# Two-half transformer layer on one core: three x buffers, spread loads, pace 1.3, and a softmax with one wide exponential

### Which function is being tuned?

```python
def attention(queries, keys, values):            # 16 heads of 32, S = 77 keys
    q, k, v = queries @ Wq.T + bq, keys @ Wk.T + bk, values @ Wv.T + bv
    scores = einsum('blhe,bshe->bhls', q, k)
    attn = softmax(scores * 32 ** -0.5, axis=-1)
    return einsum('bhls,bshe->blhe', attn, v) @ Wo.T + bo

def ffn(h):                                      # MLP of 2048, and 2048 experts of one row each
    q = (h @ Wq).reshape(b, t, 2, 4, 64)
    sim = einsum('btphn,hkpn->pbthk', q, keys)
    sc, ix = top_k(sim, 8)                       # two halves, 64 keys each
    scores, pk = top_k(all 8 x 8 sums of sc, 8)  # 8 of 64, per head
    idx = expert numbers of pk
    w = silu(h . down_embed[idx]) * softmax(scores)
    return silu(h @ Wg + bg) * (h @ Wu + bu) @ Wd + bd + sum(w * up_embed[idx])

x = x + attention(layernorm(x), ctx, ctx)
x = x + ffn(layernorm(x))
```

### What was edited?

`x` gets a third buffer. Its loads, four of 256 KB, are issued one per block ahead of the tile that needs them, and so are the stores; before, the four loads were issued together, behind a wait for the stores of two tiles before. The planes of weights are issued in the retrieval of the tile before. `BEGIN` goes from 30 to 22, `RATE` from 1.2 to 1.3, and some costs are changed. In the softmax VectorE subtracts each head's maximum and writes the scores to SBUF, ScalarE takes one exponential over 1232 elements per 128 tokens, and VectorE sums. Tile 0's preparation is spread over its scores, its second norm goes token group by token group, and block 0's first weights are split ahead of its `sim` pieces. The retrieval's `cand`, `picked` and `part` share one buffer.

```diff
-BEGIN = 30
+BEGIN = 22
-COST = {"load": 0.2, ... "flip": 1.4, "q": 1.6, "pause": 1.2, "score": 1.0, "soft": 1.8, ...}
+COST = {... "flip": 1.9, "q": 1.6, "pause": 1.8, "score": 1.0, "soft": 2.8, ...}
-RATE, FIRST_RATE = 1.2, 1.7
+RATE, FIRST_RATE = 1.3, 1.7
...
-            def load(i):
-                if i > 1:
-                    sp.wait_ge(out_out[i % 2], 16 * TT * (i // 2))
-                for t in range(TT):
-                    sp.dma_start(xt[i % 2][:, t, :], x_v[i][:, t, :]).then_inc(x_in[i % 2], 16)
-                ... (planes keys and vals, or wq)
+            def load_x(i, t):
+                if i > 2:
+                    sp.wait_ge(out_out[i % 3], 16 * TT * (i // 3))
+                sp.dma_start(xt[i % 3][:, t, :], x_v[i][:, t, :]).then_inc(x_in[i % 3], 16)
+            def retrieve(i, t, j):
+                if i + 1 < NST and j == 0 and t < 2:
+                    ... (t == 0: keys or wq of tile i + 1; t == 1: vals or wo)
...
-                        if n % NB == 3 and i:
-                            store(sp, i - 1)
+                        if 3 <= n % NB < 3 + TT and i:
+                            store(i - 1, n % NB - 3)
+                        if 1 <= n < 1 + TT:
+                            load_x(1, n - 1)
+                        if NB - 2 * TT <= n % NB < NB - TT and i + 2 < NST:
+                            load_x(i + 2, n % NB - NB + 2 * TT)
...
 # TensorE, score: what frees the bank of two pieces before
-                    pe.wait_ge(exped, (i * TT + t) * KD + g - 1)
+                    pe.wait_ge(softmax_in, 2 * ((i * TT + t) * KD + g - 1))
...
 # VectorE, score
                 v.tensor_reduce(mx[:, hs], view, AX.X, ALU.max).then_inc(softmax_in, 1)
-                v.tensor_scalar(guard[:, hs], mx[:, hs], -(E ** -0.5), None, ALU.mult).then_inc(softmax_in, 1)
+                v.tensor_tensor(probs_of(i, t)[:, g * SW:(g + 1) * SW].rearrange("p (h s) -> p h s", h=HG), view,
+                                mx[:, hs].unsqueeze(2).to_broadcast([P, HG, S]), ALU.subtract).then_inc(softmax_in, 1)
 # VectorE, soft
-                v.reciprocal(rden[:, :], den[t % 2][:, :]).then_inc(softmax_den, 1)
+                v.tensor_reduce(den[:, :], p3, AX.X, ALU.add).then_inc(softmax_den, 1)
+                v.reciprocal(rden[:, :], den[:, :]).then_inc(softmax_den, 1)
...
 # ScalarE, score
-                for h in range(g * HG, (g + 1) * HG):
-                    c = (h - g * HG) * S
-                    last = a.activation(probs_of(i, t)[:, h * S:(h + 1) * S], bank[6 + g % 2][:, c:c + S], ACT.Exp,
-                                        bias=guard[:, h:h + 1], scale=E ** -0.5, accum_out=den[t % 2][:, h:h + 1])
-                last.then_inc(exped, 1)
+                if g == KD - 1:
+                    a.wait_ge(softmax_in, 2 * (i * TT + t + 1) * KD)
+                    a.activation(probs_of(i, t), probs_of(i, t), ACT.Exp, scale=E ** -0.5).then_inc(exped, 1)
...
 # ScalarE, start: constants are waited for at tile 0's first q, not ahead of everything
-            a.wait_ge(consts_in, N_CONST)
             for key in attention_pieces(0):
+                if key == ("q", 0, 0):
+                    a.wait_ge(consts_in, N_CONST)
                 beside([key])
...
+                elif key == ("w2", 0, KD - 1):
+                    prepared()
+                    split_first(0)
```

More of the change, by code:

```diff
@@ L37 @@
 RET_COST = [2.1, 2.1, 1.5, 1.9, 2.1, 1.1, 2.5, 1.9, 1.9]
-COST = {"load": 0.2, "keys": 1.5, "vals": 2.0, "stats": 1.0, "root": 0.8, "centre": 0.8, "wq": 1.4, "flip": 1.4, "q": 1.6, "pause": 1.2,
-        "score": 1.0, "soft": 1.8, "turn": 0.9, "pv": 1.0, "wo": 0.8, "out": 1.9, "w2": 0.8, "sim": 0.8}
+COST = {"keys": 1.5, "vals": 2.0, "stats": 1.0, "root": 0.8, "centre": 0.8, "wq": 1.4, "flip": 1.9, "q": 1.6, "pause": 1.8,
+        "score": 1.0, "soft": 2.8, "turn": 0.9, "pv": 1.0, "wo": 0.8, "out": 1.9, "w2": 0.8, "sim": 0.8}
 CREDIT = {MLP: 1.0, EXPERT: 0.8}
-RATE, FIRST_RATE = 1.2, 1.7
+RATE, FIRST_RATE = 1.3, 1.7
 ORDER = ([(MLP, j) for j in range(FB)] + [(EXPERT, j) for j in range(EB)]) * NST
@@ L48, in attention_pieces @@
 def attention_pieces(i):
-    out = [("load", i)]
+    out = []
     if i and i % (NST // B) == 0:
@@ L53, in attention_pieces @@
     out += [("stats", i, 0, t) for t in range(TT)]
-    out += [("root", i, 0), ("wq", i, 0)] + [("centre", i, 0, t) for t in range(TT)] + [("wq", i, 1)]
+    out += [("root", i, 0, 0, TT)] + [("centre", i, 0, t) for t in range(TT)] + [("wq", i, 0), ("wq", i, 1)]
     out += [("flip", i, 0, t) for t in range(TT)]
@@ L74, in attention_pieces @@
             out.append(wo.pop(0))
[L75 to L79, removed]
+    out += wo + [("pause", i)]
+    if i == 0:
+        for t in range(TT):
+            out.append(("out", i, t))
+            if t:
+                out.append(("centre", i, 1, t - 1))
+            out.append(("root", i, 1, t, t + 1))
+        out += [("flip", i, 1, 0), ("centre", i, 1, TT - 1), ("flip", i, 1, 1), ("w2", i, 0), ("flip", i, 1, 2), ("w2", i, 1),
+                ("flip", i, 1, 3), ("w2", i, 2), ("w2", i, 3)]
+    else:
+        out += [("out", i, t) for t in range(TT)]
+        out += [("root", i, 1, 0, TT), ("w2", i, 0), ("centre", i, 1, 0), ("centre", i, 1, 1), ("w2", i, 1),
+                ("centre", i, 1, 2), ("flip", i, 1, 0), ("centre", i, 1, 3), ("flip", i, 1, 1), ("w2", i, 2),
+                ("flip", i, 1, 2), ("w2", i, 3), ("flip", i, 1, 3), ("pause", i)]
     out += [("sim", i, t) for t in range(TT)]
@@ L215, in program @@
         stage2_in = [sem(f"stage2_in{i}") for i in range(STAGES)]
-        x_in, out_out = [sem(f"x_in{i}") for i in range(2)], [sem(f"out_out{i}") for i in range(2)]
+        x_in, out_out = [sem(f"x_in{i}") for i in range(3)], [sem(f"out_out{i}") for i in range(3)]
         ident = sb("ident", [P, P])
@@ L226, in program @@
         zero = sb("zero", [P, ST])
-        xt = [sb(f"xt{i}", [P, TT, D]) for i in range(2)]
+        xt = [sb(f"xt{i}", [P, TT, D]) for i in range(3)]
         bq_c = [bias_col[:, k:k + 1] for k in range(KD)]
@@ L251, in program @@
         std, rstd = sb("std", [P, TT]), sb("rstd", [P, TT])
-        mx, guard, rden = (sb(n, [P, NH]) for n in ("mx", "guard", "rden"))
-        den = [sb(f"den{t}", [P, NH]) for t in range(2)]
+        mx, den, rden = (sb(n, [P, NH]) for n in ("mx", "den", "rden"))
         with ExitStack() as early:
@@ L290, in program @@
         total, inv = sb("total", [P, H]), sb("inv", [P, H])
-        same, part = sb("same", [P, HT, HT], bf16), sb("part", [P, HT, HT])
+        same, work = sb("same", [P, HT, HT], bf16), sb("work", [P, HT * HT])
+        part = work[:, :].rearrange("p (a b) -> p a b", a=HT)
+        picked = work[:, 0:2 * HT * TOP].rearrange("p (a b) -> p a b", b=TOP)
+        cand = work[:, 2 * HT * TOP:2 * HT * TOP + HC]
         def probs_of(i, t):
@@ L297, in norm_at, with roots_at @@
             return ((i * 2 + half) * TT + t) * NORM_STEPS
+        def roots_at(i, half, t):
+            return 1 + half * (t + 1) if i == 0 else 1 + TT + 2 * (i - 1) + half + 1
         planes = []
@@ L338, in program, with turn_bank @@
         PREPARED = 13
+        def turn_bank(i, c):
+            return 7 if i or c % 2 == 0 else 5
         def flip(pe, b, col, src, rows=P, cols=P):
@@ L438, in q @@
             def q(i, g):
-                if g == 0:
+                if g == 0 and i % (NST // B) == 0:
                     load_plane(i, "wo", flat(woT))
@@ L509, in prepare, with vals_of @@
                     last.then_inc(pre_pe, 1)
+            def vals_of(b_):
                 pe.wait_ge(mat_in["v"], 16)
@@ L565, in turn @@
             def turn(i, c):
-                n = min(P, NS - c * P)
-                if c:
+                n, b = min(P, NS - c * P), turn_bank(i, c)
+                if c == 0:
+                    pe.wait_ge(softmax_in, 2 * (i + 1) * TT * KD)
+                elif i:
                     pe.wait_ge(turned_low, i * NC + c)
-                else:
-                    pe.wait_ge(exped, (i + 1) * TT * KD)
+                elif c > 1:
+                    pe.wait_ge(turned_low, c - 1)
                 for t in range(TT):
@@ L573, in turn @@
                         pe.wait_ge(probs_scaled, i * TT + t + 1)
-                    last = flip(pe, 7, t * P, probs_of(i, t)[:, c * P:c * P + n], cols=n)
+                    last = flip(pe, b, t * P, probs_of(i, t)[:, c * P:c * P + n], cols=n)
                 last.then_inc(probs_flipped, 1)
@@ L670, in tensor_program @@
                 beside([key])
[L671 to L677, removed]
+                if key == ("flip", 0, 0, 1):
+                    keys_of(0)
+                elif key == ("score", 0, 0, KD - 1):
+                    vals_of(0)
+                elif key == ("score", 0, 1, KD - 1):
+                    keys_of(1)
+                elif key == ("score", 0, 2, KD - 1):
+                    vals_of(1)
+                elif key == ("score", 0, TT - 1, KD - 1):
```

(68 more changed lines are left out.)

70 lines of the change are left out of this document (35 added, 35 removed).

### Where does the old version spend its time?

The page is one execution under the profiler, slowest core; times in us unless marked ns, Lnnn a source line. Parts: engine busy times, 40 slices in busy tenths (PEclk is TensorE's granted clock), DMA queues, the critical chain, the costliest instruction groups (busy, mean ns, idle before and its releaser), DMA issues.

```text
span 2599.3 us, 31269 instructions
## 1 busy us (share of the span) xinstructions
PE 2342.9 (90%) x10216; PEld 1879.6 (72%) x10216; DVE 1684.4 (65%) x3784; ACT 1207.8 (46%) x2590; POOL 1231.7 (47%) x1105
## 2 busy tenths in 40 slices
PE   5677899999999899989999779998899978999979
PEld 4455678777787678877787557876778766787867
DVE  4569556965679456975579355794567755588434
ACT  2434544447444644547344363444634445444323
POOL 2027741677137731677117760177512773137720
PEclk9789999999999999999999889999999989999989
DMA  3515344563457334673248742587335873258843
GB/s 131 203 40 104 66 117 130 117 135 70 131 136 148 71 81 145 130 173 74 84 141 122 117 65 82 156 125 113 78 110 133 125 100 69 77 107 125 93 103 105
DMA packets 160512, 288.19 MB, mean 111 GB/s; under 512 B 49246, under 2 KB 49246, under 8 KB 156766
## 3 DMA queue, kind: packets, MB, share of 16 engines
q1 hardware_dynamic: 127582, 285.61, 50.8%
q0 software_dynamic: 32768, 0.59, 1.0%
HBM read 240.76 MB, written 45.00 MB: 110 GB/s over the span
## 4 chain that ended last, share of the span: by engine, by line
PE 42%; DVE 19%; POOL 12%; ACT 11%; issue 8%; DMA 6%; SPq 1%; ACTq 0%; DVEq 0%; POOLq 0%
PE bank L344 13%; PE bank L346 13%; PE bank L345 13%; POOL routing L1180 12%; ACT plain L1052 3%; DMA out<-xt 2%; PE bank L341 2%; DMA plane<-in_wqT 2%; DVE first0L L925 1%; ACT L1105 1%; ACT last_probs L1052 1%; DVE first1L L925 1%; DVE gate L944 1%; ACT L1052 1%; DVE mx L773 1%
## 5 line engine op out<-in xcount | busy, mean ns | idle before, releaser
L1180 POOL DMA_INDIRECT routing<-share,place x1024 | 1129.3, 1103 | 735.0 <-DVE place L893 378.7
L344 PE MATMUL bank<-zT,first0H 128*128 128x512 f32 x768 | 314.0, 409 | 66.9 <-DVE first0L L925 57.0
L344 PE MATMUL bank<-zT,first1H 128*128 128x512 f32 x768 | 313.2, 408 | 25.8 <-DVE gate L939 21.1
L345 PE MATMUL bank<-zT,first0H 128*128 128x512 f32 x768 | 308.0, 401 | 0.0
L346 PE MATMUL bank<-zT,first0L 128*128 128x512 f32 x768 | 307.9, 401 | 0.0
L346 PE MATMUL bank<-zT,first1L 128*128 128x512 f32 x768 | 307.3, 400 | 0.0
L345 PE MATMUL bank<-zT,first1H 128*128 128x512 f32 x768 | 306.9, 400 | 0.0
L1172 POOL TENSOR_TENSOR xt<-xt,bd_row 128x512 f32<-128x512 f32 x32 | 51.3, 1612 | 522.8 <-DVE zn L717 499.1
L1113 ACT ACTIVATE hid1H<-gate 128x512 fp32r<-128x512 f32 x128 | 81.0, 633 | 373.2 <-PE bank L346 220.3
L1113 ACT ACTIVATE hid0H<-gate 128x512 fp32r<-128x512 f32 x128 | 81.0, 633 | 323.0 <-PE bank L346 140.6
L344 PEld LDWEIGHTS bank<-zT,first0H 128*128 128x128 f32 x768 | 148.4, 193 | 105.8 <-issue 62.6
(11 more groups left out here) (157 smaller groups left out, 4995.1 us busy)
## 6 DMA issues: line engine op xcount, KB each, us to landing
stage<-in_mlp SPq DMA_DIRECT2D x128, 512.0 KB, 7.5
stage<-in_experts SPq DMA_DIRECT2D x256, 256.0 KB, 2.8
routing<-zero SPq DMA_DIRECT2D x64, 512.0 KB, 4.5
stage<-in_mlp SPq DMA_DIRECT2D x128, 256.0 KB, 8.4
dense<-routing SPq DMA_DIRECT2D x128, 256.0 KB, 3.4
routing<-share,place POOLq DMA_INDIRECT x1024
xt<-in_x SPq DMA_DIRECT2D x32, 256.0 KB, 7.0
plane<-in_wqT SPq DMA_DIRECT2D x8, 1024.0 KB, 10.3
```

Of the source, the lines that this page charges most:

```text
L344: pe.matmul(o, lH, rH, start=start, stop=False)
L345: pe.matmul(o, lH, rL, start=False, stop=False)
L1180: g_.indirect_dma_start(out=table[i], out_offset=bass.IndirectOffsetOnAxis(ap=place[i % 2][:, t, k:k + 1], axis=0), in_=share[i % 2][:, t, ...
```

### How fast was the old version?

| what | value |
|---|---|
| median time | 2598.77 us |
| the profiled execution: its time, its span | 2600.55 us, 2599.3 us |
| TensorE busy | 2342.9 us (90%), mean granted clock 0.962 |
| VectorE busy | 1684.4 us (65%) |
| ScalarE busy | 1207.8 us (46%) |
| GpSimd busy | 1231.7 us (47%) |
| first matmul of block 0 | at 165.77 us |
| ScalarE's first square root, after 4.99 us of waiting for the load of `bd_row` | at 16.36 us |
| tile 0's softmax: from its first to its last exponential | 57.54 to 92.45 us |
| TensorE busy and clock, 0 to 60, 60 to 140 and 140 to 190 us | 35.68 at 1.00, 51.67 at 0.74, 36.83 at 0.83 |
| TensorE busy in 300 to 330, 450 to 480, 870 to 900 us | 22.64, 30.00, 22.68 |
| VectorE busy in 480 to 510 and 780 to 810 us | 29.28, 29.48 |

### What was expected?

TensorE, busy 2343 of 2599 us, was taken as the bound, with only its idle time and slow start to win. Gains of 35, 40 and 22 us gave 2502, set to 2508 us for some losses; range 2465 to 2560.

### Faster or slower?

New time over old: 0.9577, so faster.

The changed kernel takes 2487.64 us (2486.59 to 2490.85, 4 runs), against 2598.93 us of the kernel before beside it: 111 us less, a ratio of 0.9577, 95% interval 0.955 to 0.9604. In a later comparison it took 2488.64 us, ratio 0.9626 (0.9576 to 0.9676), because there the kernel before took 2585.52 us, 97 us more. A profile shows one execution, and it is not always one near the median: the profiled execution of the kernel before took 2600.55 us, at the long end of its runs, so differences between profiled spans (114 us here) can exceed those between medians.

A forecast was written before the change was run, and what follows sets the result against it.

The forecast's parts named there:

- the softmax: Attention scores: bank free after maximum and 0.5 us subtraction, not 2.2 us; TensorE's 66 us waits mostly go, gain 35 us.
- the loads of x with the faster pace: SyncE's queue: third buffer removes most stalls behind stores, seen as TensorE's 57 us waits for first0L; together 40 us.
- the start: Before block 0 at 165.8 us: shorter tile 0 softmax, earlier square root, pipelined norm, early weight split; some 22 us earlier.
- The pace: Last tile: sooner attention and faster pace finish scatters earlier, against SyncE's 29.7 us wait; within the 40 us.
- slightly better: Clock, whole kernel: a slightly better clock set against losses from denser VectorE and tile order; no separate size.
- The way to slower: Retrieval: VectorE, 98% busy, gets 65 us more, gate and split work late; near 2625 us, slower at 0.04.

### Why was the prediction right, and where its steps were not?

The forecast was 2508 us, between 2465 and 2560, from three gains: 35 us for the softmax, 40 us for the loads of x with the faster pace, 22 us for the start. Measured were 2487.6 us. Direction and range held; no term of the sum had both its size and its reason right. That the total came within 21 us is in part luck: the softmax brought less than half of its term, and a gain spread over the later tiles, which the sum did not contain, filled in.

**Main cause: x is loaded before VectorE needs it.** With the loads' part alone (third buffer, x one quarter per block ahead, planes in the retrieval before) the kernel takes 2535.5 us beside 2579.3 us, 44 of the change's 97 to 111 us (the one or the other by the comparison taken). The forecast of 40 us was near, its mechanism only in part. It read SyncE's 30 us wait for the stores of x as the cause, with the next blocks' weights queued behind it, and credited the third buffer. With the third buffer alone the kernel takes 2573.2 us, 6 us less. The weights were not missing (ScalarE, which reads them first, waited 0.2 us for them in the whole span): VectorE, which takes its instructions in order, stood 66.0 us (six waits, the longest 23.2 us, 6.7 us at the very first tile) in the statistics of an x that was issued at the moment when it was wanted, and the split of the next weights stood behind that. The wait for the stores is in this: it delayed the load behind the longest wait by 15.4 us. But with the buffer alone that load, issued 13.9 us sooner, takes 14.5 to 19.3 us to land instead of 8.8 to 13.0, and VectorE still waits 46.0 us in all; with the loads spread ahead 6.3 us. The row that shows it, `stats <- DMA xt<-in_x`, is a wait of VectorE; the forecast was built on those of TensorE and SyncE. The planes of weights moved ahead together with x, and ScalarE's 10.5 us of waits for them went too; what share of the 44 us is theirs stays open.

**Softmax: right in kind, too large.** The prediction took 66 us of TensorE's waits off, gave half back and expected 35 us. Alone the softmax brings 10 us (2569.4 beside 2579.3), taken out of the changed kernel it costs about 14 (2502.7 against 2488, with runs from 2493 to 2506). The subtraction costs 479 ns, as estimated at 0.5 us, and VectorE's 53 us of extra work did not outweigh the gain, alone or in the whole. Two steps were off. The prediction added up four exponentials and four accumulator reads to 2.2 us, but they overlap and take 1.34 us: from the start of the maximum until the bank comes free it was 2.25 us before, and it is 0.99 us now. And what was taken off did not all reach the end. The chain behind the last exponential became longer by the sum over 1232 columns (1427 ns): with the softmax alone TensorE waits 31.2 us for the scaled probabilities, where it waited 10.4 us for them and 10.5 us for the last exponentials. In the changed kernel TensorE's waits in the softmax are 34.3 us, against 54.2 us with the old softmax put back, but its longest wait at tile 0's scatters is 18.4 us against 7.8: half of the 20 us stands there again.

**The pace: right only at the last tile.** The prediction had the faster pace finish the last tile's scatters sooner. It does: TensorE's wait near the end, 13.2 us before, is 3.5 and 5.0 us in two profiles of the changed kernel, and is back at 16.7 us when the changed kernel gets the pace of before. But the whole kernel gains only 2 to 3 us by the pace (2491.0 without it), as its second and third stretches from tile end to tile end become 6.4 and 4.1 us longer. And the pace on its own, which the prediction did not consider, costs 85 us (2664.5): VectorE then waits 105.9 us for x, and ScalarE 31.7 us for the planes of the second batch's keys and values. With the early loads beside it that loss is gone (2533.3 against 2535.5 us with the loads alone). The early loads of x and planes are what makes the pace harmless.

**The start: 22 us expected, 10 found.** Block 0 starts at 155.6 instead of 165.8 us. The prediction had tile 0's exponentials fill 35 us of ScalarE; they are spread over 35 us and take 21 of them (16 groups of four, 1.34 us each). So a shorter softmax was not to be had there: from the first maximum to the last it is 34.1 us before, 34.3 us after and 35.1 us with the new softmax alone, where block 0 starts at 168.7 us. With the old softmax put back into the changed kernel it is 37.2 us. What comes sooner is the first maximum, at 39.8 instead of 56.8 us: the first square root is at 9.7 instead of 16.4 us, and keys and values are prepared between the scores. These parts were not tried one by one. Of the 17 us 10 reach block 0, as SyncE issues tile 0's output projection only at 107.6 us, behind small copies and the clearing of tables, and TensorE waits 16.5 us for its split. With that load issued earlier, block 0 starts at 148.0 us and the kernel takes 2476.9 us (8 us less by the profiled spans). Nor did the 10 us reach the first tile's end (503.6 against 506.4 us). On the way SyncE waits 43.3 us for tile 0's scatters, 128 in a row on GpSimd, one each 1.26 us, from 175 to 362 us with gaps. VectorE waits 21.3 us for the routing rows that come behind them, and TensorE 18.4 us for what VectorE splits next. VectorE's timeline of the changed kernel there:

```profile
368.83 0.69 DVE L985 TENSOR_TENSOR gate<-dense,gate 128x512 f32<-128x512 f32 x1 [21.29 <-DMA dense<-routing]
369.44 0.68 DVE L831 TENSOR_TENSOR narrow<-bank,narrow 80x512 fp32r<-80x512 f32 x1
```

What the forecast left out is the new order of pieces within every later tile's attention (the splits of `wq` behind the centring, a pause ahead of `out`). The kernel with new loads, pace, start and order takes 2502.7 us, that with loads and pace only 2533.3 us. These 31 us are more than the start: the profiles put 9 us before block 0 and the rest in the stretches behind it, without saying how much, as they are of a long execution of the one kernel and the shortest of the other, 47 us apart. That the rest is the order of the pieces was not tried by itself.

**The clock** gave back more than the forecast's "slightly better": TensorE's busy time fell by 27 us with the same number of matmuls, at a mean granted clock of 0.977 instead of 0.962. It is lower where long waits stand. In the stretch from 1408 to 1735 us before, with the 18 us stall in it, the matmuls took 289.5 us at 0.95; as many matmuls, 1265, in the stretch before it 283.4 us at 0.99. Windows of the kernel before:

```profile
1109.40:1408.20 298.80, 283.36 (x1265) 228.89 (x1264) 209.06 (x455) 152.65 (x325) 151.07 (x132) 0.99 0.51 120
1408.20:1735.50 327.30, 289.52 (x1265) 232.17 (x1264) 213.55 (x486) 152.81 (x327) 160.65 (x140) 0.95 0.58 107
```

The columns are the stretch and its length, then busy us (and instructions) of TensorE, weight loads, VectorE, ScalarE and GpSimd, and TensorE's granted clock last but two. So the stretch with the 18 us stall paid about 6 us more in slower matmuls. "TensorE: Matmul & The Clock Gate" of the Trainium skill, section "What's actually happening", says that the array's clock is either 1.2 or 2.4 GHz, by how busy it has been; a mean between 0.5 and 1 agrees with a mixture of the two.

**The way to slower**, VectorE too full while retrieval runs, did not come about: VectorE's busy time rose from 1684 to 1737 us and TensorE's waits for `gate`, 29.4 us before, were 25.1 us.

In sum, by the medians, step by step from the kernel before (2579 to 2599 us): with the loads 2535, with the pace 2533, with start and order 2503, with the softmax 2488 us.

### What carries over to other kernels?

Read the waits of the in-order engine that feeds the busiest one before blaming the queue that issues the transfers: here the load was late for VectorE, and everything VectorE owed to TensorE stood behind it. The buffer bought 6 us by itself; it paid when the load was moved ahead of its first reader by more than issue to landing, and only then was the tighter pace without loss. Durations of one engine's instructions can't simply be added up to a price: here they overlapped, and 2.2 us were 1.34. Time taken from a stage shows at the end only if no fixed chain, like a run of scatters, ends last behind it.

### What did the runs show beyond that?

Two parts can have opposite signs alone and together: the pace alone cost 85 us, the loads alone gained 44 us, and both together gained 52 of 2585 us. The kernel before scattered by 30 us from run to run (2574 to 2604 us), while the changed one stayed within 2486 to 2492 us in two comparisons; a difference of 10 us between two variants could be read only from the steadier one. Nor is every variant of it steady: with the old softmax put back it ran from 2493 to 2506 us.
